# A two-layer graph attention kernel whose second layer takes its short last tile first

### What does this kernel compute?

```
e       = exp(-leaky_relu(al[src] + ar[dst], 0.1))      # one weight for each edge
rowsum  = segment_sum(e, src, N)
h_prime = segment_sum(e[:, None] * h[dst], src, N)      # h = layernorm-relu(x) @ W
out     = x + elu(h_prime / (rowsum[:, None] + 1e-5))
```

### What was edited?

The tile at place t in the order of work is now tile (t - 1) modulo 25: tile 24, the short one, comes first, then 0, 1, ... 23. Indices, positions, the `al` row, the row of `x1` and the output rows are taken by that number. The bounded copy of the indices is made of tiles 24 and 0, in four operations where there was one. The short tile is added with two matmuls for each half of a round (one in the fifth) where there were four (two), and what its matmuls and gathers don't write, half of the accumulator and one column of the unfetched blocks, is set to 0 once. TensorE waits for that before its first round. The cut diff:

```diff
-                dve.tensor_scalar(idx1_first[:, :, :], idx1[:, :, 0:2 * QW], float((N - 1) * LINES), None, ALU.min)\
-                    .then_inc(flag_set, 1)
+                for k, tile in enumerate((0, TILES - 1)):
+                    dve.tensor_scalar(idx1_first[:, 0:OWN, k * QW:(k + 1) * QW],
+                                      idx1[:, 0:OWN, tile * QW:(tile + 1) * QW], float((N - 1) * LINES), None, ALU.min)\
+                        .then_inc(flag_set, 1)
+                    dve.tensor_scalar(idx1_first[:, OWN, k * QW:k * QW + QP],
+                                      idx1[:, OWN, tile * QP:(tile + 1) * QP], float((N - 1) * LINES), None, ALU.min)\
+                        .then_inc(flag_set, 1)
...
+        def tile_of(t):
+
+            return (t - 1) % TILES
+
         def columns(t, c):
 
-            return [w for w in (range(QW * t, QW * t + QW) if c < OWN else range(QW * t, QW * t + QW, 2)) if w < NW]
+            first = QW * tile_of(t)
+            return [w for w in (range(first, first + QW) if c < OWN else range(first, first + QW, 2)) if w < NW]
...
-                sp.dma_start(x1t[:, :], rows(x1_d, t)).then_inc(x1_in, 16)
+                sp.dma_start(x1t[:, :], rows(x1_d, tile_of(t))).then_inc(x1_in, 16)
...
-                if t < TILES - 1:
-                    sp.dma_start(rows(out, t), y[:, :]).then_inc(y_out, 16)
+                if tile_of(t) < TILES - 1:
+                    sp.dma_start(rows(out, tile_of(t)), y[:, :]).then_inc(y_out, 16)
...
-                    idx = idx1_first[:, c, w:w + 1] if t < 2 else idx1[:, c, w:w + 1]
+                    n = (0 if tile_of(t) == 0 else QW) + q
+                    idx = idx1_first[:, c, n:n + 1] if t < 2 else idx1[:, c, w:w + 1]
...
-                    for q in range(P // wide):
+                    for q in range(len(columns(t, c))):
...
-            pe.wait_ge(ones_set, 1)
+            pe.wait_ge(ones_set, 4)
...
             dve.memset(ones[:, :], 1.0).then_inc(ones_set, 1)
+            dve.memset(acc[0][P // 2:P, :], 0.0).then_inc(ones_set, 1)
+            dve.memset(ring[:, 0:OWN, QW // 2:QW, D:D + 1], 0.0).then_inc(ones_set, 1)
+            dve.memset(ring_last[:, 0, QP // 2:QP, D:D + 1], 0.0).then_inc(ones_set, 1)
+            dve.wait_ge(ones_set, 4)
```

More of the change, by code:

```diff
@@ L1541, in _ @@
                     score_next(t - 1, 1)
-            dve.wait_ge(flag_set, 2)
+            dve.wait_ge(flag_set, 5)
             divide(TILES - 1)
@@ L1653, in load_al @@
                     sp.wait_ge(added, RC * (t - 1))
-                sp.dma_start(neg_al[t % 2][:, :], al_d[t:t + 1, :].to_broadcast([P, P])).then_inc(al_in[t % 2], 16)
+                sp.dma_start(neg_al[t % 2][:, :], al_d[tile_of(t):tile_of(t) + 1, :].to_broadcast([P, P])).then_inc(al_in[t % 2], 16)
             load_al(0)
@@ L1671, in _ @@
                 sp.wait_ge(y_done, t + 1)
-                if t < TILES - 1:
-                    sp.dma_start(rows(out, t), y[:, :]).then_inc(y_out, 16)
-                else:
-                    sp.dma_start(out[t * P:t * P + EVEN, :], y[0:EVEN, :]).then_inc(y_out, 16)
-                    sp.dma_start(out[t * P + EVEN:N, :], y[EVEN:TAIL, :]).then_inc(y_out, 16)
+                if tile_of(t) < TILES - 1:
+                    sp.dma_start(rows(out, tile_of(t)), y[:, :]).then_inc(y_out, 16)
+                else:
+                    sp.dma_start(out[N - TAIL:N - TAIL + EVEN, :], y[0:EVEN, :]).then_inc(y_out, 16)
+                    sp.dma_start(out[N - TAIL + EVEN:N, :], y[EVEN:TAIL, :]).then_inc(y_out, 16)
             sp.wait_ge(y_out, 16 * (TILES + 1))
@@ L1814, in outside @@
                                   .to_broadcast([P, OWN, QW, WIN]),
-                                  loc1[:, 0:OWN, QW * t:QW * t + QW].rearrange("p c (q o) -> p c q o", o=1)
+                                  loc1[:, 0:OWN, QW * tile_of(t):QW * tile_of(t) + QW].rearrange("p c (q o) -> p c q o", o=1)
                                   .to_broadcast([P, OWN, QW, WIN]), ALU.not_equal).then_inc(other_done, 1)
@@ L1818, in outside @@
                                   iota[:, :].rearrange("p (a n) -> p a n", a=1).to_broadcast([P, QP, PAIR]),
-                                  loc1[:, OWN, QP * t:QP * t + QP].rearrange("p (k o) -> p k o", o=1)
+                                  loc1[:, OWN, QP * tile_of(t):QP * tile_of(t) + QP].rearrange("p (k o) -> p k o", o=1)
                                   .to_broadcast([P, QP, PAIR]), ALU.not_equal).then_inc(other_done, 1)
@@ L1863, in finish @@
                 if t >= 1:
-                    dve.wait_ge(y_out, 16 * t)
+                    dve.wait_ge(y_out, 16 * (t + 1))
                 then(dve.scalar_tensor_tensor(out=y[:, :], in0=mm[:, :], scalar=0.0, in1=below[:, :],
```

### Where does the old version spend its time?

The page is one execution under the profiler, slowest core; times in us unless marked ns, Lnnn a source line. Parts: engine busy times, 40 slices in busy tenths (PEclk is TensorE's granted clock), DMA queues, the critical chain, the costliest instruction groups (busy, mean ns, idle before and its releaser), DMA issues. The chain is left out here.

```text
span 1873.2 us, 29133 instructions
## 1 busy us (share of the span) xinstructions
PE 1520.4 (81%) x11093; PEld 808.1 (43%) x11093; DVE 1224.9 (65%) x2821; ACT 448.9 (24%) x768; POOL 1032.1 (55%) x1062
## 2 busy tenths in 40 slices
PE   4797999987637777778877787637999999999996
PEld 2343544543324444444444444303555455555554
DVE  4999999998746777777777777724444444444442
ACT  3232332233001212221222122212222122222221
POOL 1121212121277777777777775077777777777740
PEclk9899899989858898898889889867999999999998
DMA  7232332232199999999999999299999999999971
GB/s 245 78 95 71 95 99 80 80 116 76 57 399 399 406 402 397 396 404 389 405 399 398 403 401 353 98 368 408 408 408 404 404 406 404 392 406 407 400 266 52
DMA packets 170583, 556.01 MB, mean 297 GB/s; under 512 B 32195, under 2 KB 37178, under 8 KB 170080
## 3 DMA queue, kind: packets, MB, share of 16 engines
q0 software_dynamic: 128128, 417.93, 57.0%
q1 hardware_dynamic: 38708, 122.21, 17.9%
q10 hardware_dynamic: 3600, 13.93, 2.0%
HBM read 547.51 MB, written 54.98 MB: 322 GB/s over the span
## 5 line engine op out<-in xcount | busy, mean ns | idle before, releaser
L1119 POOL DMA_INDIRECT ring<-layer_rows,idx x360 | 392.2, 1090 | 145.2 <-issue 102.4
L1689 POOL DMA_INDIRECT ring<-layer_rows,idx x360 | 370.3, 1029 | 109.7 <-issue 109.4
L600 PE MATMUL mm<-w_sb,hT 128*128 128x512 f32 x800 | 364.1, 610 | 0.0
L1249 PE MATMUL acc<-ring,weight 128*32 128x256 f32 (+1 forms) x3600 | 300.5, 445 | 4.4 <-DVE weight L1391 4.4
L1751 PE MATMUL acc<-ring,weight 128*32 128x512 f32 x1600 | 203.3, 627 | 36.7 <-ACT weight L1699 36.3
L600 PEld LDWEIGHTS mm<-w_sb,hT 128*128 128x128 f32 x800 | 153.7, 197 | 175.8 <-issue 175.8
L1249 PEld LDWEIGHTS acc<-ring,weight 128*32 128x32 f32 (+1 forms) x3600 | 143.6, 130 | 113.6 <-issue 62.8
L477 POOL CAST row_l<-asd 128x4 bf16<-128x4 f32 x25 | 4.7, 189 | 337.4 <-DVE asd L689 337.4
L1833 DVE TENSOR_TENSOR weight<-neg_al,ring 128x128 f32<-128x128 f32 x100 | 29.2, 292 | 233.3 <-DMA ring<-layer_rows,idx 198.3
L1356 DVE TENSOR_REDUCE highest<-wide 128x4 f32<-128x512 f32 x125 | 85.1, 681 | 146.7 <-PE wide L1203 145.8
L1783 PE MATMUL mm_l<-w_high,hT_high 128*128 128x512 f32 x400 | 166.0, 415 | 1.8 <-DVE y L1865 1.8
(11 more groups left out here) (278 smaller groups left out, 2316.4 us busy)
## 6 DMA issues: line engine op xcount, KB each, us to landing
layer_rows<-row_l ACTq DMA_DIRECT2D x25, 544.0 KB
layer_rows<-row_l SPq DMA_DIRECT2D x25, 544.0 KB, 6.7
x<-xb SPq DMA_DIRECT2D x25, 512.0 KB
x1t<-x SPq DMA_DIRECT2D x25, 512.0 KB, 8.9
xt<-in_x_dram SPq DMA_DIRECT2D x24, 512.0 KB, 5.6
xb<-in_x_dram SPq DMA_DIRECT2D x24, 512.0 KB
own<-layer_rows SPq DMA_DIRECT2D x24, 512.0 KB
out_dram<-y SPq DMA_DIRECT2D x24, 512.0 KB
```

The lines of the kernel that those rows point to most:

```text
L600: last = pe.matmul(mm[k][:, f * HALF:(f + 1) * HALF], hT[k][:, c, :], w_sb[:, c, f * HALF:(f + 1) * HALF], start=c == 0, stop=c == KC - 1)
L1119: pool.indirect_dma_start(out=ring[:, t % 2, blocks(c), :][:, q, :], out_offset=None, in_=lines_of(table0), in_offset=bass.IndirectOffsetO ...
L1249: last = pe.matmul(acc[t % 2][k * n:(k + 1) * n, h, :], by[:, k, h, :], ring[:, t % 2, blocks(c), h * C:(h + 1) * C][:, k, :], start=c == ...
L1689: pool.indirect_dma_start(out=fetched(t, c)[:, q, :], out_offset=None, in_=lines_of(table1), in_offset=bass.IndirectOffsetOnAxis(ap=idx, a ...
```

### What were the times without the change?

| what | value |
|---|---|
| median of three runs (lowest to highest) | 1876.62 us (1876.25 to 1878.88) |
| span of the profiled execution, first to last instruction | 1873.2 us |
| TensorE matmul busy | 1520.4 us (81%) |
| VectorE busy | 1224.9 us (65%) |
| GpSimd busy | 1032.1 us (55%) |
| ScalarE busy | 448.9 us (24%) |
| indirect gathers (software queue) | 417.93 MB, 57.0% of 16 DMA engines over the span |
| mean granted clock of TensorE | 0.907 |

### Did it help?

Faster: a run takes 0.52% less time than it did.

| | before | changed |
|---|---|---|
| median of 6 runs (lowest to highest) | 1877.29 us (1876.25 to 1879.02) | 1868.49 us (1865.93 to 1874.12) |
| ratio, 95% interval | | 0.9948 (0.9933 to 0.9964) |
| profiled execution: time, span | span 1873.2 us | 1870.98 us, 1869.6 us |
| TensorE matmul busy, mean granted clock | 1520.4 us, 0.907 | 1513.0 us, 0.910 |

The kernel is faster, by 8.8 us in the medians. The profiled execution of the changed kernel was one of its slower ones, 2.5 us above the median.

The account below looks back on a forecast made before the run. GpSimd's gather issue was taken to set the last gather's time, TensorE's lag and 44.4 us of work the rest. The fifth round 11.3 us earlier, less 1 us, took 10.3 us off: 1866.3 us, range 1861.5 to 1871.5 us.

Parts of the forecast that it names:

- the end: End of layer two: with a full tile last, its fifth round is added at 1817.5 us, 11.3 us earlier.
- Their number stays, so I expect the last gather to be issued at the same time as before: GpSimd in layer two: gathers issued one behind the other at 1.33 us each, the last still near 1806.8 us.
- That the short tile puts TensorE behind: Short tile last: nine gathers in half the time, whole projection between rounds; fifth round 22.1 us after last gather.
- The lag behind the last gather: Last tile, now full: fifth round added 10.7 us after its last gather, most of it the landing, 9.94 us.
- The strongest way to the other side: Start of layer two: half filled slots hold GpSimd 15 us, giving 1881 us; chance of over 0.2% slower 0.03.
- The price of the preparation: Store of 128 rows instead of 53, four index operations and memsets: 1 us given back.

### Why was the prediction right in its time and only half right in its reason?

The time held: 1866.3 us was forecast in a range of 1861.5 to 1871.5 us, and 1868.49 us was measured.

**The main cause: the short tile leaves TensorE behind, and at the start of the second layer, where TensorE waits for rows anyway, this costs nothing; so a full tile can stand at the end without GpSimd being held elsewhere.** A tile is added up in five rounds; from the end of the last gather to the fifth round of the last tile it took 22.1 us before and 13.9 us with the change (12.5 us in a second profile), while all the gathers took 588.0 us (587.6 us) after 586.8 us. Together that is 6.9 us (8.8 us) less, of 8.8 us gained. The prediction had the end; why the start lets the end count was not in it.

That the start takes up the backlog shows behind the second tile. Its fifth round came 18.7 us after its last gather in the changed kernel (17.4 us in the second profile) and 18.6 us in the kernel before, and 17.5 to 20.3 us in the four other kernels that began with two full tiles, so the short tile ahead of it had added nothing. The gather and the round, before and then changed:

```profile
1267.45 0.99 POOL L1689 DMA_INDIRECT ring_last<-layer_rows,idx_first  x1 [0.30 <-issue]
...
1287.02 3.68 PE L1751 MATMUL acc<-ring_last,weight 128*64 128x512 f32 x8
```

```profile
1261.14 0.99 POOL L1700 DMA_INDIRECT ring_last<-layer_rows,idx_first  x1 [0.30 <-issue]
...
1280.84 3.03 PE L1762 MATMUL acc<-ring_last,weight 128*64 128x512 f32 x8
```

Read from the start, the same gain is an earlier first finish: 80.1 us after the first gather instead of 91.7 us, and behind it the other 24 tiles take nearly what they took, 553.5 us against 550.3 us. The waits of TensorE in the kernel before that ended between 1225 and 1300 us (us in total, times, longest; the longest began 4.5 us ahead of the first gather; the weights named here wait for the rows in turn, for which VectorE waited 33.9 us in the same stretch):

```profile
PE acc L1751 <- ACT weight L1699: 33.5, 7, 19.1
```

The same from 1300 to 1850 us:

```profile
PE sums L1761 <- DVE w_sum L1845: 13.1, 22, 1.4
...
PE acc L1751 <- ACT weight L1699: 2.8, 5, 1.3
```

That is 33.5 us of waits at the start, and then less than one us in a tile. From there on the two are all but level: the gathers of a full tile came 24.0 us apart (22 tiles from 23.1 to 550.9 us after the first gather), and TensorE, where it had a backlog, behind a short tile in the middle, finished six tiles 23.0 us apart. So what lag there is shrinks by about 1 us in each full tile. A short tile put where TensorE waits brings its half set of gathers forward; one put where TensorE works still costs it its 23 us. The number of gathers ahead of the first finish doesn't decide it: the program finishes the first tile only behind the gathers of the first three, so with the short tile third nine fewer stood ahead of it too, and it came no earlier, after 92.4 us.

**The step that failed: "Their number stays, so I expect the last gather to be issued at the same time as before".** It came true for the change (588.0 us of gathers instead of 586.8) but not for the reason given. The short tile costs TensorE as much as a full one and feeds it for half as long, so it leaves a backlog wherever TensorE is busy, and the ring of five slots, which GpSimd fills and TensorE empties, hands that back to GpSimd. With only the order changed and the short tile third, a full tile stood at the end too, and the fifth round of the last tile began 11.6 us after the last gather, the short lag that was forecast; but GpSimd had waited 14.4 us for slots, and the time was 1878.98 us, ratio 0.9997 (0.9987 to 1.0007), no gain at all. With it last but one the ratio was 1.0003 (0.9991 to 1.0014). A full tile at the end is thus not enough. With the short tile in the middle GpSimd waited 8.3 us for slots, the lag was 10.5 us, and about half of the gain was left (ratio 0.9972, 0.9957 to 0.9987).

**That the short tile puts TensorE behind** was right: its nine gathers took 11.5 us, and TensorE's work on it is that of a full tile. Half the matmuls of its rounds didn't matter: with them alone left out the time was 1880.30 us, ratio 1.0008 (0.9996 to 1.0020), since a round of 8 took 1.91 us and one of 16 took 1.92 us. By the Trainium skill, page "TensorEngine Tiling (Array Packing)", section "Key Properties", different tiles of the array can load weights and multiply in parallel; the windows of 32 columns are such tiles, and this case's trace agrees, 1.91 beside 1.92 us.

**The lag behind the last gather** was forecast as 10.7 us and was 13.9 us in the changed kernel's first profile (12.5 us in the second), with a landing of 11.48 us for one of the last gathers where 9.94 us had been read. The lag was thus 3.2 us longer than forecast (1.8 us in the second profile) and the gathers took 1.3 us (0.8 us) more. From the first gather on, the two profiles of the changed kernel are 8.2 us and 8.7 us shorter than that of the kernel before, in line with the 8.8 us of the medians; 10.3 us had been forecast.

**The strongest way to the other side**, GpSimd held at the start by the half filled slots, did not come: its waits for slots in the whole layer were nine of 0.3 us, each no longer than its usual gap of 0.30 us between gathers. It was the right worry for the wrong place: put third, the short tile did hold GpSimd, for 9.15 us at once.

**The price of the preparation**, 1 us for the larger store, the index operations and the memsets, is within what can be told: from the last finish to the end of the span it took 11.4 us instead of 11.1, and the index operations, 0.4 us of VectorE, are followed by 3.9 us in which it waits anyway.

What stays open: no run changed the number of slots, so the ring's part is read from GpSimd's waits and not tried by itself. The kernel with the short tile second, which gained (ratio 0.9953), also leaves out the matmuls of the empty windows (groups of 32 nodes), and the one with it third doesn't; leaving them out was tried alone only with the short tile last. From the first gather to the first finish TensorE's mean granted clock was 0.81 in the changed kernel and 0.72 in the kernel before, and 0.83 and 0.74 with the short tile second and third; how much of the earlier first finish that makes was not told apart. And the pace of the gathers was put down to GpSimd's issue; the 16 DMA engines were busy all the time too, with 404 GB/s from 1317 to 1800 us in the kernel before, and which of the two sets the 24.0 us of a tile is not shown.

### What carries over to other kernels?

Where two engines of a pipeline are nearly level, a piece of work that is short for the feeding engine and full for the working one belongs where the working engine still waits for its first data; look for the idle time of the fill. A time that fits a forecast doesn't confirm its reason: one run with the same end and another start, the short tile third, showed that the end alone gains nothing. And before an order is changed, ask what the finite ring does with the backlog, as it can move a wait from the end to the middle and keep the sum.

### What did the runs show of the hardware?

Matmuls on different groups of 32 columns overlap so fully that leaving out two of four saves nothing: 1.91 us for 8 records, 1.92 us for 16, and for groups of 64 columns 1.93 us for 4, 1.94 us for 8. The busy time of these matmuls agrees: with only those of the empty windows left out it was 204.0 us, after 203.3 us. In the changed kernel it was 197.3 us, but 200.4 us also in the kernel with the short tile third, which leaves none out, so such a fall is no sign of saved matmuls. What moves this time is the clock: in the kernel before a round of 16 records took 3.64 us from 1234.65 us on, at a granted clock of 0.50 (1.2 GHz) behind a wait of 19.1 us, and 1.92 us from 1244.92 us on, at 1.00 (2.4 GHz).

Before the last part of the last projection TensorE is nearly idle for about 4 us (1842.8 to 1846.9 us in the kernel before, with four transposes between), the last 1.84 us of it for the last finish but one. Behind that pause the clock was sometimes low, with the same program: in the kernel before the granted clock was 0.50 (1.2 GHz) from 1847.7 to 1850.6 us, with 8 matmuls in 2.9 us, and 1.00 (2.4 GHz) behind it; in the changed kernel it was 1.00 from 1845.1 to 1848.0 us, with 14 matmuls in 2.9 us; in a second profile of the changed kernel it was 0.50 again, from 1841.6 to 1844.2 us. At about 0.2 us a matmul and seven or eight of them this is a variation of some 1.5 us between executions, and no part of the change.
